# Query and key parts in DRAM by rows of their stacks, the first layer norm applied on VectorE, and the softmax sums inverted two units later

## The diff under test

The DRAM tensor of parts becomes two, laid out as the stacks' rows (part, row in the head, head, column), so that a stack row is contiguous. ScalarE's queue stores the first and second parts, SyncE's the third; GpSimd stores none. A stack is filled by three transfers instead of six. The load of the third x block goes behind the key stack's, and that of the fourth behind the first query stack's. The norm of the first layer is applied by VectorE, GpSimd keeps the power; VectorE takes the first four tiles' statistics ahead of the value tiles. In the attention loop `move_quad` comes before the query loads of batches 2 and 3, and the sums are inverted, and the second norm's statistics taken, two units later.

```diff
-        qk_parts = nc.dram_tensor("qk_parts", [3, D, NK + B * S], BF16, kind="Internal").ap()
+        k_parts = nc.dram_tensor("k_parts", [3, DH, NH, NK], BF16, kind="Internal").ap()
+        q_parts = nc.dram_tensor("q_parts", [B, 3, DH, NH, S], BF16, kind="Internal").ap()
...
+        def part_rows(u, t):
+
+            i, m = divmod(u, 2)
+            rows = k_parts[t, :, 8 * m:8 * m + 8, S * i:S * i + S] if u < 4 else q_parts[i - 2, t, :, 8 * m:8 * m + 8]
+            return rows.rearrange("d h n -> h d n")
...
             load_x(1)
+
+            def store_second(u):
+
+                part = part_k[:, u] if u < 4 else part_q[:, u % 2]
+                sp.wait_ge(pj_split, u + 1)
+                sp.dma_start(part_rows(u, 2), part[:, 2]).then_inc(d_kpart if u < 4 else d_qpart[u % 2], 16)
+
+            for u in range(4):
+                store_second(u)
+            sp.wait_ge(d_kpart, 192)
+            rows_k = k_parts.rearrange("t d h n -> (t d) (h n)")
+            sp.dma_start(kstk[0:64].rearrange("p h n -> p (h n)"), rows_k[0:2 * DH].unsqueeze(0).broadcast_to([2, 2 * DH, NH * NK])).then_inc(d_kstk, 16)
+            sp.dma_start(kstk[64:80].rearrange("p h n -> p (h n)"), rows_k[2 * DH:3 * DH]).then_inc(d_kstk, 16)
+            sp.dma_start(kstk[80:96].rearrange("p h n -> p (h n)"), rows_k[0:DH]).then_inc(d_kstk, 16)
             load_x(2)
 
-            order_k, order_q = (0, 1, 0, 1, 2, 0), (0, 0, 1, 1, 0, 2)
-            sp.wait_ge(d_kpart, 64)
-            for r, t in enumerate(order_k):
-                sp.dma_start(kstk[r * DH:(r + 1) * DH], qk_parts[t, :, 0:NK].rearrange("(h d) n -> d h n", d=DH)).then_inc(d_kstk, 16)
-            sp.wait_ge(mm_tok, 4)
-            load_x(3)
-
             def load_queries(b):
-                for r, t in enumerate(order_q):
-                    sp.dma_start(qstk[r * DH:(r + 1) * DH, b % 2],
-                                 qk_parts[t, :, NK + b * S:NK + (b + 1) * S].rearrange("(h d) n -> d h n", d=DH)
-                                 ).then_inc(d_qstk[b], 16)
+                for m in range(2):
+                    sp.wait_ge(d_qpart[m], 48 * (b + 1))
+                parts = q_parts[b].rearrange("t d h n -> t d (h n)")
+                for r, rows in ((0, parts[0].unsqueeze(0).broadcast_to([2, DH, NH * S])),
+                                (32, parts[1].unsqueeze(0).broadcast_to([2, DH, NH * S])), (64, parts[0:3:2])):
+                    sp.dma_start(qstk[r:r + 32, b % 2].rearrange("p h n -> p (h n)"), rows).then_inc(d_qstk[b], 16)
 
             sp.wait_ge(v_mm, KC)
             for b in range(2):
-                for m in range(2):
-                    sp.wait_ge(d_qpart[m], 16 * (b + 1))
+                store_second(4 + 2 * b)
+                store_second(5 + 2 * b)
                 load_queries(b)
+                if b == 0:
+                    sp.wait_ge(mm_tok, 4)
+                    load_x(3)
+            store_second(8)
+            store_second(9)
...
             for j in range(NQ + 1):
-                if j in (4, 8):
-                    b = j // 4 + 1
-                    sp.wait_ge(st_mm, 16 * j)
-                    for m in range(2):
-                        sp.wait_ge(d_qpart[m], 16 * (b + 1))
-                    load_queries(b)
                 if j:
                     move_quad(j - 1)
+                if j in (4, 8):
+                    sp.wait_ge(st_mm, 16 * j)
+                    load_queries(j // 4 + 1)
                 if j + 1 < NQ:
                     store_maxima(j + 1)
...
-                pool.wait_ge(pj_split, u + 1)
-                m = u % 2
-                cols = (u // 2) * S
-                pool.dma_start(qk_parts[:, m * P:(m + 1) * P, cols:cols + S].rearrange("t p n -> p t n"),
-                               split_of(u)).then_inc(d_kpart if u < 4 else d_qpart[m], 16)
...
             for j in range(4):
-                normal_tile(0, j, ln_out)
-            split_queries(0)
+                rstd_of(0, j)
+            split_pair(4)
...
+            def split_pair(u):
+
+                project_out(u)
+                project_out(u + 1)
+                for i in (u, u + 1):
+                    act.wait_ge(pj_out, i + 1)
+                    act.dma_start(part_rows(i, 0), split_of(i)[:, 0]).then_inc(d_kpart if u < 4 else d_qpart[i % 2], 16)
+                middle_out(u)
+                middle_out(u + 1)
+                for i in (u, u + 1):
+                    act.wait_ge(pj_mid, i + 1)
+                    act.dma_start(part_rows(i, 1), split_of(i)[:, 1]).then_inc(d_kpart if u < 4 else d_qpart[i % 2], 16)
...
-            for j in range(NT):
-                for k in range(7 * (j - 9), min(7 * (j - 8), LEAD)) if j >= 9 else ():
-                    reduce_max(k)
+            for j in range(4):
                 dve.wait_ge(tok_out, j + 1)
                 ln_stats(j)
+                if j:
+                    ln_apply(0, j - 1)
+            dve.wait_ge(d_load["v"], 48)
+            for kc in range(KC):
+                value_tile(kc)
+                if kc == 1:
+                    ln_apply(0, 3)
+            for j in range(4, 9):
+                dve.wait_ge(tok_out, j + 1)
+                ln_stats(j)
+                ln_apply(0, j)
+            for j in range(9, NT):
+                for i, k in enumerate(range(7 * (j - 9), min(7 * (j - 8), LEAD))):
+                    reduce_max(k)
+                    if i == 2 and j > 9:
+                        ln_apply(0, j - 1)
+                dve.wait_ge(tok_out, j + 1)
+                ln_stats(j)
+            ln_apply(0, NT - 1)
             for n in range(NU_ATT):
...
-                if n % KC == 3 and n >= KC:
+                if n % KC == 5 and n >= KC:
                     invert_sums(n // KC - 1)
-                if n >= 24 and n % 16 in (8, 9):
+                if n >= 24 and n % 16 in (10, 11):
```

More of the change, by code:

```diff
@@ L507, in _ @@
             store_maxima(0)
+            store_second(10)
+            store_second(11)
             sp.wait_ge(mm_tok, NT)
@@ L611, in rstd_of, with normal_tile @@
                 pool.tensor_tensor(rstd[:, j:j + 1], var_eps[:, j:j + 1], minus_half[:, 0:1], ALU.pow).then_inc(ln_rstd, 1)
[L613 to L617, removed]
+            def normal_tile(j):
+                rstd_of(1, j)
+                pool.wait_ge(ln_rstd, NT + j + 1)
+                pool.tensor_scalar(xn[:, j, :], h_res[:, j, :], mv[:, j, 0:1], rstd[:, j:j + 1], ALU.subtract, ALU.mult).then_inc(ln1_out, 1)
             def split_of(u):
@@ L631, in take_second @@
                 pool.tensor_tensor(split_of(u)[:, 2], proj[:, u % 2], split_of(u)[:, 1], ALU.subtract).then_inc(pj_split, 1)
-                pool.wait_ge(pj_split, u + 1)
-                m = u % 2
-                cols = (u // 2) * S
-                pool.dma_start(qk_parts[:, m * P:(m + 1) * P, cols:cols + S].rearrange("t p n -> p t n"),
-                               split_of(u)).then_inc(d_kpart if u < 4 else d_qpart[m], 16)
[L638 to L642, removed]
+            def split_pair(u):
+                take_first(u)
+                take_first(u + 1)
+                take_second(u)
+                take_second(u + 1)
             def pad_maxima(m):
@@ L684, in binarize @@
                     pstep(ins)
[L686 to L691, removed]
+            split_pair(0)
+            split_pair(2)
             for j in range(4):
-                normal_tile(0, j, ln_out)
-            split_queries(0)
+                rstd_of(0, j)
+            split_pair(4)
             for j in range(4, 9):
-                normal_tile(0, j, ln_out)
-            split_queries(1)
+                rstd_of(0, j)
+            split_pair(6)
             for j in range(9, 13):
-                normal_tile(0, j, ln_out)
-            split_queries(2)
-            normal_tile(0, 13, ln_out)
+                rstd_of(0, j)
+            split_pair(8)
+            rstd_of(0, 13)
             pad_maxima(0)
-            for j in range(14, NT):
-                normal_tile(0, j, ln_out)
-            split_queries(3)
+            rstd_of(0, 14)
+            rstd_of(0, 15)
+            split_pair(10)
             pool.wait_ge(ln_out, NT)
@@ L718, in _ @@
                     for t in range(2 * i, 2 * i + 2):
-                        normal_tile(1, t, ln1_out)
+                        normal_tile(t)
                 if j + 1 < NQ:
@@ L795, in project_out @@
                 if u >= 6:
-                    act.wait_ge(d_qpart[u % 2], 16 * (u // 2 - 2))
+                    act.wait_ge(d_qpart[u % 2], 48 * (u // 2 - 2))
                 which = 0 if u >= 4 else 1
@@ L822, in queries_out @@
                     turn_out(0, j)
[L823 to L826, removed]
+                split_pair(4 + 2 * b)
             def maxima_row(m):
@@ L878, in _ @@
                     for m in range(2):
-                        act.wait_ge(d_qpart[m], 16 * B)
+                        act.wait_ge(d_qpart[m], 48 * B)
```

(16 more changed lines are left out.)

## The computation

```python
def reference(x, L0_tok_weight, L0_tok_weighted_sum, ...):
    h = einsum('bhid,oi,od->bho', x, weighted_sum, weight)      # token mix, x: (4, 512, 256, 4)
    h = h + attn0(layernorm(h), ...)
    h = h + ffn0(layernorm(h), ...)            # binarized weights, 256 -> 1024 -> 256, gelu
    h = h + attn1(layernorm(h), ...)           # gated delta rule, 16 heads
    h = h + ffn1(layernorm(h), ...)            # 8 experts, the best one for each token
    return h

def layernorm(x):
    return (x - mean(x)) / sqrt(var(x) + 1e-5)

def attn0(queries, keys, values, ...):         # keys, values: 1024 x 256; 16 heads of 16
    q = relu(queries @ Wq_w.T + Wq_b)
    k = relu(keys @ Wk_w.T + Wk_b)
    v = relu(values @ Wv_w.T + Wv_b)
    score = einsum('bhsd,bhtd->bhst', heads(q), heads(k)) / sqrt(16)
    a = einsum('bhst,bhtd->bhsd', softmax(score), heads(v))
    return a.transpose(0, 1, 3, 2).reshape(q.shape) + queries
```

## Where the time went without the edit

| what | value |
|---|---|
| median of 3 runs | 1514.72 us (1511.83 to 1520.32) |
| profiled execution, its own time | 1520.0 us |
| its span | 1518.2 us |
| mean granted TensorE clock | 0.818 |
| busy: TensorE matmul | 1190.1 us (78%) |
| busy: TensorE weight load | 745.9 us (49%) |
| busy: VectorE | 789.8 us (52%) |
| busy: ScalarE | 502.1 us (33%) |
| busy: GpSimd | 316.2 us (21%) |

### Its profile

One profiled execution on the slowest core, in us unless ns is written; L12 is line 12 of the kernel. 1 busy time (PEld: TensorE's weight loads), 2 busy tenths in 40 slices (PEclk: granted clock), 3 DMA queues, 4 the chain that ended last, 5 costly groups with the idle time before them and its releaser, 6 DMA issues.

```text
span 1518.2 us, 33893 instructions
## 1 busy us (share of the span) xinstructions
PE 1190.1 (78%) x14742; PEld 745.9 (49%) x14742; DVE 789.8 (52%) x1653; ACT 502.1 (33%) x829; POOL 316.2 (21%) x403
## 2 busy tenths in 40 slices
PE   7778998999999999979456154755577559999991
PEld 5544322332323246645234143644455449999991
DVE  2155886797999203313887987366545601121212
ACT  2213776676777831123343011211111211111110
POOL 3535110465511121100211002022200220000004
PEclk9888999999999999979755555555556769999996
DMA  9972004004000020010000000000000189888853
GB/s 318 164 92 101 16 26 61 23 23 63 25 26 20 32 92 1 0 45 1 0 2 2 0 2 2 4 5 5 5 5 5 40 298 370 292 316 291 317 200 114
DMA packets 68709, 129.23 MB, mean 85 GB/s; under 512 B 9234, under 2 KB 47698, under 8 KB 62674
## 3 DMA queue, kind: packets, MB, share of 16 engines
q1 hardware_dynamic: 64930, 115.14, 26.0%
q0 software_dynamic: 3632, 11.93, 2.3%
HBM read 107.60 MB, written 19.40 MB: 84 GB/s over the span
## 4 chain that ended last, share of the span: by engine, by line
PE 64%; DVE 16%; issue 7%; DMA 5%; ACT 4%; POOL 3%; SPq 0%; POOLq 0%; DVEq 0%; ACTq 0%
PE ps L1463 11%; PE ps L1076 7%; PE ps L1148 7%; PE ps L1135 6%; PE ps L1474 5%; PE ps L1239 4%; PE ps L1202 4%; PE ps L1213 4%; DVE arena L1684 3%; PE ps L1088 2%; PE ps L1362 2%; PE ps L1394 2%; DVE arena L1686 2%; DMA av_dram<-arena 2%; DVE arena L1524 1%
## 5 line engine op out<-in xcount | busy, mean ns | idle before, releaser
L1524 DVE TENSOR_REDUCE arena<-ps 128x1 f32<-128x512 f32 x512 | 322.8, 683 | 81.1 <-PE ps L1076 79.8
L864 ACT ACTIVATE arena<-ps 128x1024 f32<-128x1024 f32 x256 | 248.1, 1021 | 89.8 <-PE ps L1135 89.6
L1076 PE MATMUL ps<-arena 96*128 96x512 bf16 x512 | 184.3, 390 | 19.8 <-DMA arena<-qk_parts 10.0
L1463 PE MATMUL ps<-arena 128*128 128x128 f32 x1472 | 170.7, 277 | 1.9 <-issue 1.4
L1463 PEld LDWEIGHTS ps<-arena 128*128 128x128 f32 x1472 | 170.2, 194 | 3.8 <-issue 1.8
L1135 PE MATMUL ps<-arena 98*128 98x512 bf16 x512 | 153.8, 384 | 1.8 <-ACT arena L864 1.4
L1148 PE MATMUL ps<-arena 128*32 128x512 f32 x1024 | 139.0, 615 | 0.6 <-ACT arena L864 0.6
L1855 DVE TENSOR_TENSOR arena<-ps,arena 128x256 f32<-128x256 f32 x92 | 39.1, 425 | 165.4 <-ACT arena L1006 165.4
L1076 PEld LDWEIGHTS ps<-arena 96*128 96x128 bf16 x512 | 42.8, 97 | 162.6 <-DVE arena L1524 116.7
L1006 ACT ACTIVATE arena<-ps 128x256 f32<-128x256 f32 x92 | 35.3, 384 | 207.9 <-PE ps L1463 207.9
L611 POOL TENSOR_TENSOR rstd<-var_eps,minus_half 128x1 f32<-128x1 f32 x64 | 38.6, 604 | 269.4 <-DVE var_eps L1509 269.1
(11 more groups left out here) (230 smaller groups left out, 1649.2 us busy)
## 6 DMA issues: line engine op xcount, KB each, us to landing
arena<-in_ew SPq DMA_DIRECT2D x23, 2048.0 KB, 8.2
arena<-in_ew SPq DMA_DIRECT2D x23, 1024.0 KB, 10.7
arena<-in_x_t SPq DMA_DIRECT2D x4, 2048.0 KB, 21.8
arena<-qk_parts SPq DMA_DIRECT2D x24, 256.0 KB, 10.0
qk_parts<-arena POOLq DMA_DIRECT2D x12, 384.0 KB, 6.6
av_dram<-arena SPq DMA_DIRECT2D x16, 256.0 KB, 2.0
arena<-qk_parts SPq DMA_DIRECT2D x6, 512.0 KB, 18.1
xs_dram<-arena POOLq DMA_DIRECT2D x1, 2944.0 KB, 11.8
```

Source lines behind the costliest of these rows:

```text
L864: act.activation(prob[:, n % 2, 2 * g:2 * g + 2, :], ps[:, 2 * g:2 * g + 2, :], ACT.Exp, scale=DH ** -0.5).then_inc(exp_out, 1)
L1076: pe.matmul(ps[:, bank, :], qstk[0:NPART, b % 2, h, qt * P:(qt + 1) * P], kstk[0:NPART, h, half * S:(half + 1) * S], start=True, stop=True ...
L1463: mm = pe.matmul(ps[:, m, (2 * half + i) * ET:(2 * half + i + 1) * ET], ew1[:, slot, c, col:col + P], xst[:, t % 2, c, :], start=(c == 0), ...
L1524: dve.tensor_reduce(mxq[:, m % 2, half, qt, h % 4:h % 4 + 1], ps[:, bank, :], AX.X, ALU.max).then_inc(max_out, 1)
```

## Expected

The prediction took TensorE to set the pace in the front and summed 1514.7 - 15 (front) - 8.6 (VectorE's waits) + 8 + 8 (new waits) to about 1507 us, 1506 with a warmer clock; range 1490 to 1524.

## Measured

Change in run time: +12.4%.

The changed kernel takes 1706.17 us, the median of 4 runs (1703.73 to 1710.17), against 1517.52 us before (median of 4). The ratio is 1.1243, with a 95% interval from 1.1184 to 1.1301: it is 12% slower, far outside the range.

The account below looks back on a forecast made before the run.

Parts of the forecast that it names:

- the stack is filled from long rows instead of the load of 14.35 us: Front: filling the first query stack from long rows was expected to remove TensorE's 10.0 us wait on it.
- VectorE applies the norm, 6 us: Front: VectorE norms before most value tiles, so the first four transposes find their input; 6 us off the 9.2 us wait.
- The 13 to 16 us for the whole front: Front: total forecast saving up to the attention loop, 13 to 16 us, entered in the sum as 15.
- 6 and 10 less 3: Front: 6 us from the norm, 10.0 us from the stack, less 2 us of VectorE applies and 1 us of ScalarE issues.
- the 8.6 us of VectorE's waits go: Attention loop: new queue order and later reciprocal were to remove TensorE's 8.6 us of waits on VectorE's maxima.
- 0 to 1.2 us of new wait in some 13 quads, 8 us in all: Attention loop: maxima queued behind the later reciprocal were to make TensorE wait this much, 8 us in total.
- the bound of 2.0 us each: Attention loop: upper limit taken for each of three dependent transfers behind the reciprocal: its store, the maxima's store and load.
- 5.5: Attention loop: the later reciprocal was to end about 5.5 us ahead of TensorE's need for the next quad's maxima.
- 4 us each at the two quads with query loads: Attention loop: new wait where a query load now stands ahead of the maxima, 4 us each, 8 us together.
- The way to the other side, 1536 us: Loop: chain misses by over 2 us every quad, 8 us behind query loads; 45 us back against 24 gained; slower 0.23.
- A little from a warmer TensorE clock: Whole kernel: a warmer TensorE clock was to take the forecast from about 1507 to 1506 us.
- forecast about 7 us longer: Attention loop: net of 8.6 us of waits removed against 8 us and another 8 us of new waits for the maxima.

## Looking back

### Why the prediction was wrong

The main cause of the slowdown, 119 of some 189 us: the stacks' new loads have a leading dimension of two, so each runs on about two of the 16 DMA engines (their busy share was 0.12 to 0.15 for 60 us), and the queue stands behind them. With the same long rows sent as separate rows, and nothing else changed, the kernel took 1586.8 us instead of 1706.17. The second cause, 69 us, is the chain of transfers behind the later inversion: with the sums inverted and the statistics taken at their old places, and nothing else changed, it took 1636.99 us. Of these two moves the inversion alone, made in the kernel before, cost 35.5 us; the statistics were not moved alone.

- **The front: "the stack is filled from long rows instead of the load of 14.35 us", and the wait of 10.0 us on it was to go.** This step failed first and cost most. It took a load of long rows to be quicker and never asked over how many DMA engines it goes. The load took 35.67 us, and the key stack's 2048 KB kept the engines at a share of 0.12 to 0.15 until about 120 us. The x block behind it made TensorE wait 68.0 us, SyncE's next issue took 61.18 us, and the query stack added 26.2 us of wait. The prediction had not looked at x at all, though the change puts the third block, issued at 13.8 us before, behind that stack. Even with separate rows the long rows gained little: the load took 13.03 us against 14.35, but the query parts' store ahead of it 15.97 us against 10.64, and TensorE still waited 3.5 us for the stack and 5.8 us for x, together nearly the old 10.0.
- **The front: VectorE applies the norm, 6 us.** This was right in mechanism. The waits of 9.2 us on GpSimd's tiles went, and 1.2 us on VectorE's are left in the traces with separate rows, where the loop starts about 8 us earlier. The 13 to 16 us for the whole front counted the stack's 10 us besides; its terms as listed, 6 and 10 less 3, give 13, and the sum took 15.
- **The loop: the 8.6 us of VectorE's waits go.** They went (no such wait is left in the loop of the changed kernel), but were paid for at once: the query loads now stand ahead of the maxima.
- **The loop: "0 to 1.2 us of new wait in some 13 quads, 8 us in all".** The mechanism was named, and mis-sized. In the kernel before with the reciprocal alone moved, the 13 waits are 28.6 us, 2.2 each, and the kernel is 35.5 us slower (1549.58 against 1514.13). The three transfers came near the bound of 2.0 us each in sum, but not one by one: reciprocals' store 1.41, maxima's store mostly 2.9 to 3.7 (it stands behind the spread of the reciprocals, which the prediction had left out), their load about 1.5. And the lead was shorter: in one pass the reciprocal ended at 187.04 us and TensorE stood waiting from 192.05, 5.0 us later and not 5.5. What the prediction had not priced is TensorE after each wait: in the changed kernel eight matmuls of attention times values that take 1.00 us in steady state took 1.87 us in the unit behind it. With the reciprocal alone moved, TensorE was busy 1200.2 us instead of 1190.1; 28.6 of waits and 10.1 of slower matmuls, less the 8.6 us of VectorE's waits that went, make 30.1, and the span grew by 29.5 (1547.7 against 1518.2).
- **The loop: 4 us each at the two quads with query loads.** They were over 31 us each, as those loads too have a leading dimension of two: a store of 8 KB of maxima behind them took 30.87 us, with the DMA engines busy at a share of 0.12 to 0.13 (350 to 378 us). With separate rows, and the inversion and statistics at their old places, they are still about 10.2 us each. With the query loads put back ahead of the quad's move as well they vanish: 1509.93 us against 1520.68 (the kernel before, beside each: 1518.52 and 1514.13).
- **The way to the other side, 1536 us.** It named the right chain in the loop, waits of over 2 us in every quad behind the reciprocal, but was still 170 us short, for it too took the loads to be quick.
- **"A little from a warmer TensorE clock".** It went the other way: the mean granted clock fell from 0.91 to 0.78 in the front and from 0.97 to 0.88 in the loop, with the waits.

In sum the front was forecast 13 to 16 us shorter and came out 75 longer; the loop was forecast about 7 us longer and came out 110 longer. The loop's 110 us add up from rows: 88.2 on the maxima less the 8.6 of before, 9.1 on GpSimd's padding, and 21.5 of TensorE's own busy time (403.42 against 381.96) at a mean clock of 0.88 instead of 0.97.

What stays open: why the parts' stores take about 16 us instead of 10.64. They go by 8 heads of 16 rows now, from other queues. The load of an x block runs beside them, but one did in the kernel before too (issued at 37.77 us, landed 38.4 us later), so that alone is not the difference. How the 69 us divide between the inversion and the statistics in the changed kernel stays open too.

### What to carry to other kernels

Read the leading dimension of each transfer before its bytes: a broadcast that writes two copies in one instruction looks like fewer transfers, and here moved 2 MB on about two engines of 16, with all that was queued behind it held up. When a wait of one engine is moved later, follow the queue that resumes behind it up to the next consumer, and add every transfer that stands in it, those no one waits for among them. A move that removes one wait (8.6 us here) by changing the order of one queue only pays if what now stands later has that much slack.

### What the runs showed of the hardware

A slow transfer blocked more than its own bytes: a store of 128 KB took SyncE 61.18 us to issue while the key stack's load ran, and an x block that was issued 0.46 us after the stack's last load landed 89.2 us later. With the stack sent as separate rows, the same two issues of stores (L489) took 3.47 us together instead of 69.40, and the x block landed after 27.0 us.

Short waits of TensorE cost about a third more than their length: with the reciprocal alone moved, 28.6 us of waits, 13 of 2.2 us, came with 10.1 us more of matmul time. The front of the changed kernel shows the same after a long one: where TensorE had stood idle, the granted clock was 0.50, the lower of its two levels, and pairs of mix matmuls took 0.85 us at 164.29 us, just after the wait, and 0.43 us from 167.58 us on. The Trainium skill (TensorE: Matmul & The Clock Gate, What's actually happening) names the two levels, 1.2 and 2.4 GHz; the ratio of 0.85 to 0.43 agrees.
